# Side work of a fused attention and expert kernel: roots, masks and weights to GpSimd, scalings to ScalarE, the last block in another order

### What is the reference?

```
x = x + norm(attention(norm(x)))
x2 = norm(x)
score = sigmoid(x2 @ gate_w);  biased = score + bias
group = sum of the two largest biased of each 8 experts
keep the 4 best groups of 8;  pick the 6 largest biased in them
weight = 2.5 * score / sum of picked scores
x = x + norm(sum over picked e of weight_e * ffn_e(x2) + shared_ffn(x2))
```

### What was edited?

The Newton steps leave VectorE: GpSimd takes the inverse root with four small operations (a power of -0.5 among them). ScalarE scales the normed tokens. The score is a hyperbolic tangent plus one, so that no reciprocal of 256 elements is left, and the factor 2.5 moves into the experts. The best two of each group come from one instruction for eight maxima per group. GpSimd adds the bias, masks the groups, and multiplies keys and weights. In `last_quad` SyncE loads the weights, ScalarE stores the shared results, GpSimd stores the rows and computes nothing but two roots, and the shared product is on VectorE; the maxima are taken over the earlier keys first.

```diff
 def quad_steps(n):
     if n == QUADS - 2:
-        offsets = dict(y=(-11, -11, -10, -10, -9, -9), x1=(-8, -8, -7, -7, -6, -6),
-                       x2=(-4, -3), logit=(-2,), select=(-1, -1, 0, 0, 1, 1, 2), key=(4,))
-    elif i == 0:
-        offsets = dict(y=(-10, -9, -7, -6, -4, -3), x1=(-2, 0, 1, 3, 4, 6),
-                       x2=(8, 9), logit=(48,), select=(50, 52, 54, 56, 58, 60, 62), key=(64,))
...
+        norms = dict(y=(-11, -11, -10), y_rstd=(-9,), y_add=(-8, -8), x1=(-7, -7, -6), x1_rstd=(-5,), x1_apply=(-4, -4), x2=(-3, -2))
+        scores = dict(logit=(-1,), biased=(0,), groups=(0, 0, 1, 1, 2, 2), mask=(3,), top=(4, 4), chosen=(5,), key=(6,), total=(6,), weight=(7,))
     else:
+        at = 17 if i else 0
+        norms = dict(y=(-10, -9, -8), y_rstd=(-6,), y_add=(-3, -2), x1=(-1, 0, 1), x1_rstd=(3,), x1_apply=(5, 6), x2=(8, 9))
...
+        at = 68 if i else 46
+        scores = dict(logit=(0,), biased=(2,), groups=(4, 5, 6, 7, 8, 9), mask=(11,), top=(13, 14), chosen=(16,), key=(18,), total=(18,), weight=(20,))
...
-X_STEPS, X_POOL_STEPS = (37, 38, 39, 40, 42, 43, 45, 46, 47), (54, 55, 62, 63)
-PASS_STEPS = (84, 88, 92, 96, 100, 104, 106)
+X_STEPS = dict(x=(35, 36, 37, 38, 39), x_rstd=(41,), x_apply=(43, 44, 45, 46))
+PASS_STEPS = (92, 95, 98, 101, 104, 107)
...
+VECTOR_STAGES = stages_by_step(("x", "y", "y_add", "x1", "groups", "top", "total", "pass"))
+SCALAR_STAGES = stages_by_step(("x_apply", "x1_apply"))
+POOL_STAGES = stages_by_step(("x_rstd", "y_rstd", "x1_rstd", "biased", "mask", "chosen", "weight"))
...
+def inverse_root(pool, link, kept, mv, rstd, shift, done):
+    tiles = rstd.shape[1]
+    work = kept.work[:, 0:tiles]
+    link(pool.tensor_tensor(work, mv[:, :, 1], kept.eps[:].broadcast_to([P, tiles]), ALU.add))
+    link(pool.tensor_tensor(rstd, work, kept.half[:].broadcast_to([P, tiles]), ALU.pow))
+    link(pool.tensor_tensor(work, mv[:, :, 0], rstd, ALU.mult))
+    if shift.shape[1] == tiles:
+        last = pool.tensor_tensor(shift, kept.zero[:].broadcast_to([P, tiles]), work, ALU.subtract)
...
+    last.then_inc(done, 1)
...
+            def group_stage(n, i):
+                if i < 4:
...
+                    for g in range(GROUPS_R):
+                        of = slice(8 * g, 8 * g + 8)
+                        last = dve.max(kept.spare[:, i, of], kept.biased[:, i, of])
                     link(last)
+                elif i == 4:
+                    link(dve.tensor_reduce(kept.group_score[:], by_group(kept.spare)[:, :, 0:2], AX.X, ALU.add))
                 else:
+                    best_groups(dve, link, settled, kept).then_inc(penalty_done, 1)
...
+            def x_apply(b, i):
+                if i == 0:
+                    act.wait_ge(x_rstd, b + 1)
+                for t in (2 * i, 2 * i + 1):
+                    act.activation(xw[:, t], xw[:, t], ACT.Identity, bias=kept.x_shift[:, t:t + 1], scale=kept.x_rstd[:, t:t + 1]).then_inc(applied, 1)
...
+            def add_bias(n):
+                pool.wait_ge(score_done, n + 1)
...
+                pool.tensor_tensor(kept.biased[:], kept.score[:], kept.bias[:].unsqueeze(1).broadcast_to([P, 4, EXPERTS]), ALU.add).then_inc(biased_done, 1)
+
+            def mask_groups(n):
+                pool.wait_ge(penalty_done, n + 1)
+                pool.tensor_tensor(by_group(kept.biased), by_group(kept.biased), kept.penalty.unsqueeze(2).broadcast_to([P, 4 * GROUPS_R, 8]),
+                                   ALU.add).then_inc(masked, 1)
...
+            def chosen(n):
+                pool.wait_ge(picked_done, n + 1)
+                pool.tensor_tensor(pairs(kept.biased[:]), pairs(kept.picked[:]), kept.order_of(n), ALU.mult).then_inc(key_done, 1)
+                pool.tensor_tensor(kept.spare[:], kept.score[:], kept.picked[:], ALU.mult).then_inc(product_done, 1)
...
@@ last_quad
             for n in range(LAST):
-                sp.dma_start(xs[:, n], x2t_rows[n]).then_inc(xs_in[n], 16)
-            store_weights(LAST - 1)
...
+                sp.dma_start(xs[:, n], x2t_rows[n]).then_inc(xs_in[(n + 1) // 2], 16)
+            for n in range(EARLY // LOADS):
+                sp.dma_start(w_early[:, n * LOADS:(n + 1) * LOADS],
+                             consts["expert_w"][n * LOADS:(n + 1) * LOADS].rearrange("e p n -> p e n")).then_inc(w_in[n], 16)
...
             gate_up(0)
             gate_up(1)
+            transpose_x2()
             down(0)
-            transpose_x2()
+            logits()
             gate_up(2)
-            logits()
...
-            for n in range(EARLY // LOADS):
-                act.dma_start(w_early[:, n * LOADS:(n + 1) * LOADS],
-                              consts["expert_w"][n * LOADS:(n + 1) * LOADS].rearrange("e p n -> p e n")).then_inc(w_in[n], 16)
-            activated(0)
-            activated(1)
+            gate_tanh(0)
+            x1_apply()
+            gate_tanh(1)
+            x2_copies()
             shared_out(0)
-            x2_copies()
-            activated(2)
-            logit_exp()
+            logit_tanh()
+            gate_tanh(2)
             shared_out(1)
...
+            def shared(n):
+                dve.wait_ge(tanh_done, n + 1)
+                dve.scalar_tensor_tensor(a[:, n % 2], th[:, n % 2], 1.0, gate_ps[n % 2][0:FF], ALU.add, ALU.mult).then_inc(a_done, 1)
...
+                dve.scalar_tensor_tensor(h[:, n % 2], a[:, n % 2], 0.5, up_ps[n % 2][0:FF], ALU.mult, ALU.mult).then_inc(h_done, 1)
...
+            early, late = kept.keys[:, 0:SLOTS + 2 * P], kept.keys[:, 2 * P:]
+            for i in range(SLOTS // 8):
+                largest(kept.first, early, i)
+                if i == 2:
+                    shared(1)
+            link(dve.tensor_copy(late[:, 0:SLOTS], kept.first[:]))
...
@@ shared_out, last_quad, on ScalarE
+                for u, t in enumerate(QUAD_FIRST[n % 2]):
+                    act.wait_ge(y_read, 2 * n + u + 1)
+                    act.dma_start(token_rows(y_rows, n, t, slice(0, HID)), y[:, n % 2, 2 * u:2 * u + 2]).then_inc(y_out[n % 2], 16)
...
@@ experts
-                dve.scalar_tensor_tensor(h[:, j % 2], a[:, j % 2], 0.5, up, ALU.mult, ALU.mult).then_inc(h_done, 1)
+                dve.scalar_tensor_tensor(h[:, j % 2], a[:, j % 2], 0.5 * SCALE, up, ALU.mult, ALU.mult).then_inc(h_done, 1)
```

More of the change, by code:

```diff
@@ L152, with stages_by_step @@
 V_AT = {u: n for n, u in enumerate([u for u in MISC_ORDER if u[0] == "v"])}
-X_STATS, SELECT_STAGES = 9, 7
-X_STEPS, X_POOL_STEPS = (37, 38, 39, 40, 42, 43, 45, 46, 47), (54, 55, 62, 63)
-PASS_STEPS = (84, 88, 92, 96, 100, 104, 106)
-def stages_by_step():
+X_STEPS = dict(x=(35, 36, 37, 38, 39), x_rstd=(41,), x_apply=(43, 44, 45, 46))
+PASS_STEPS = (92, 95, 98, 101, 104, 107)
+def stages_by_step(names):
     stages = {}
[L161 to L165, removed]
+    for b in range(B):
+        if b + 1 < B:
+            for name, steps in X_STEPS.items():
+                for i, s in enumerate(steps):
+                    if name in names:
+                        stages.setdefault(b * BATCH_STEPS + s, []).append((name, b + 1, i))
+        if b and "pass" in names:
+            for i, s in enumerate(PASS_STEPS):
+                stages.setdefault(b * BATCH_STEPS + s, []).append(("pass", b - 1, i))
     for n in range(QUADS - 1):
-        for kind in ("y", "x1", "select"):
-            for i, s in enumerate(quad_steps(n)[kind]):
-                stages.setdefault(s, []).append((kind, n, i))
-    return stages
-VECTOR_STAGES = stages_by_step()
-X_APPLIED = {b * BATCH_STEPS + s: (b + 1, i) for b in range(B - 1) for i, s in enumerate(X_POOL_STEPS)}
+        for name, steps in quad_steps(n).items():
+            for i, s in enumerate(steps):
+                if name in names:
+                    stages.setdefault(s, []).append((name, n, i))
+    return stages
+VECTOR_STAGES = stages_by_step(("x", "y", "y_add", "x1", "groups", "top", "total", "pass"))
+SCALAR_STAGES = stages_by_step(("x_apply", "x1_apply"))
+POOL_STAGES = stages_by_step(("x_rstd", "y_rstd", "x1_rstd", "biased", "mask", "chosen", "weight"))
 def quad(a, i):
@@ L226, in norm_stage @@
[L226 to L250, removed]
-    else:
[L252 to L257, removed]
@@ L260, in select_stage @@
[L260 to L263, removed]
-    if i == 0:
[L265 to L294, removed]
@@ new lines, in shift_of, with order_of, tiles_of, pairs @@
+    def shift_of(self, n):
+        b, half = divmod(n, 2)
+        return quad(self.shift[:, b * NT:(b + 1) * NT].unsqueeze(2), half)
+    def order_of(self, n):
+        b, half = divmod(n, 2)
+        return quad(self.order[:, b * NT:(b + 1) * NT].unsqueeze(2), half).broadcast_to([P, 2, 2, EXPERTS])
+def tiles_of(n):
+    return [t + k for t in QUAD_FIRST[n % 2] for k in range(2)]
+def pairs(a):
+    return a.rearrange("p (q t) n -> p q t n", t=2)
+def by_group(a):
+    return a[:].rearrange("p t (g n) -> p (t g) n", g=GROUPS_R)
@@ new lines, in inverse_root @@
```

(303 more changed lines are left out.)

208 lines of the change are left out of this document (78 added, 130 removed).

### What does the profiler show before the change?

The page is one execution under the profiler, slowest core; times in us unless marked ns, Lnnn a source line. Parts: engine busy times, 40 slices in busy tenths (PEclk is TensorE's granted clock), DMA queues, the critical chain, the costliest instruction groups (busy, mean ns, idle before and its releaser), DMA issues. The chain is left out here.

```text
span 2295.6 us, 34616 instructions
## 1 busy us (share of the span) xinstructions
PE 1975.1 (86%) x12006; PEld 1665.4 (73%) x12006; DVE 1519.2 (66%) x3309; ACT 1127.6 (49%) x2548; POOL 1303.5 (57%) x989
## 2 busy tenths in 40 slices
PE   3899999998898899989988899988988998378950
PEld 2788888877787788878777788777877886246740
DVE  1467666687777777788677876877687777441216
ACT  1455565655554456555545556555554554032213
POOL 6676774846465566655565648464745642144543
PEclk9999999999998999999989999999999999585555
DMA  4000000001100100001100000010001000637226
GB/s 158 15 24 19 6 19 6 19 7 45 51 19 5 38 5 24 6 29 33 56 1 15 28 6 24 14 39 33 19 6 38 15 1 28 255 140 251 48 36 220
DMA packets 69931, 103.35 MB, mean 45 GB/s; under 512 B 10374, under 2 KB 50772, under 8 KB 68736
## 3 DMA queue, kind: packets, MB, share of 16 engines
q1 hardware_dynamic: 57744, 76.62, 10.2%
q0 software_dynamic: 6816, 11.41, 2.3%
q10 hardware_dynamic: 5200, 13.11, 1.5%
HBM read 73.47 MB, written 30.04 MB: 45 GB/s over the span
## 5 line engine op out<-in xcount | busy, mean ns | idle before, releaser
L570 PE MATMUL s_ps<-kT,q 128*128 128x512 f32 (+3 forms) x2304 | 606.5, 382 | 22.7 <-ACT probs L891 21.2
L776 DVE TENSOR_TENSOR pT<-t_ps,pT 128x512 fp32r<-128x512 f32 (+3 forms) x768 | 400.7, 549 | 237.1 <-ACT pT L902 235.3
L891 ACT ACTIVATE probs<-s_ps,neg_max 128x640 f32<-128x640 f32 (+7 forms) x512 | 381.0, 744 | 219.0 <-DVE neg_max L763 217.6
L570 PEld LDWEIGHTS s_ps<-kT,q 128*128 128x128 f32 x2304 | 413.7, 197 | 68.3 <-ACT probs L891 28.7
L595 PE MATMUL av_ps<-pT,v 128*128 128x512 f32 x1728 | 454.0, 411 | 0.0
L763 DVE TENSOR_REDUCE neg_max<-s_ps 128x1 f32<-128x640 f32 (+7 forms) x512 | 384.6, 751 | 73.9 <-PE s_ps L570 63.8
L1014 POOL TENSOR_TENSOR rope<-raw,sinT 64x512 f32<-64x512 f32 x320 | 412.2, 1288 | 24.6
L902 ACT ACTIVATE pT<-t_ps 128x512 fp32r<-128x512 f32 (+3 forms) x768 | 348.4, 490 | 143.6 <-PE t_ps L580 137.5
L1011 POOL TENSOR_TENSOR cosed<-raw,cosT 128x512 f32<-128x512 f32 x160 | 206.6, 1291 | 326.7 <-ACT raw L863 317.0
L580 PE MATMUL t_ps<-k_ident,probs 128*128 128x128 f32 x2304 | 342.2, 275 | 49.2 <-DVE pT L776 39.6
L595 PEld LDWEIGHTS av_ps<-pT,v 128*128 128x128 f32 x1728 | 329.9, 198 | 64.4
(11 more groups left out here) (181 smaller groups left out, 2105.1 us busy)
## 6 DMA issues: line engine op xcount, KB each, us to landing
w_early<-in_expert_w ACTq DMA_DIRECT2D x5, 2560.0 KB, 26.8
w_staged<-in_wpack SPq DMA_DIRECT2D x47, 256.0 KB, 2.9
w_staged<-in_wpack SPq DMA_DIRECT2D x16, 512.0 KB, 3.7
w_early<-sums SPq DMA_DIRECT2D x16, 512.0 KB, 8.8
e_w_late<-in_expert_w SPq DMA_DIRECT2D x3, 2560.0 KB, 20.0
k_xw<-in_x SPq DMA_DIRECT2D x4, 1024.0 KB, 6.3
k_xb<-in_x SPq DMA_DIRECT2D x4, 1024.0 KB, 6.9
sums<-y POOLq DMA_DIRECT2D x4, 1024.0 KB, 7.3
```

Of the source, the lines that this page charges most:

```text
L570: last = pe.matmul(out, q[:, macro % 2, a, h, int(big)], kT[:, g % 2, s, lo:hi], start=(n == 0), stop=(n == 2))
L776: dve.tensor_tensor(lo, t_ps[n % 2][:, 0:count * P].rearrange("p (j n) -> p j n", n=P), hi.bitcast(F32), ALU.subtract).then_inc(t_lo, 1)
L891: act.activation(probs[:, r % 3, 0:width], s_ps[:, r % 2, 0:width], ACT.Exp, bias=neg_max[:, r % 16:r % 16 + 1], accum_out=row_sum[:, r % ...
```

### How fast was the old version?

| | |
|---|---|
| time, median of 3 | 2303.7 us (2296.81 to 2303.93) |
| profiled execution | 2297.4 us, span 2295.6 us |
| TensorE busy | 1975.1 us (86%) |
| VectorE busy | 1519.2 us (66%) |
| GpSimd busy | 1303.5 us (57%) |
| ScalarE busy | 1127.6 us (49%) |
| mean granted TensorE clock | 0.911 |

### Did it help?

Run time went down by 6.1%.

The changed kernel took 2157.2 us (median of 4, 2155.44 to 2158.23) against 2300.3 us before in the same series: ratio 0.9386, 95% interval 0.9373 to 0.9399. It is 143 us faster; 2260 us was predicted, and the range ended at 2225 us.

A forecast was written before the change was run, and what follows sets the result against it. The prediction took TensorE to set the pace through attention, with the last block straight on the path. It summed 2303.7 - 23 (attention) - 20 (last block) to about 2260 us, range 2225 to 2284 us.

The forecast's parts named there:

- both places of the gain: Attention, with lighter VectorE side work, 23 us; and the last block, straight on the path, 20 us.
- the floor: Attention: TensorE's idle share of 4.0% in the first 490 us, against 8.3% in the next two stretches of 540 us.
- a ceiling of 55 us: Attention after the first 490 us: the most that lighter side work could return, about 55 us.
- About 200 us were to go and 30 to come: VectorE's side work: about 200 us leaves, perhaps 30 us of narrow maxima is added.
- two give-backs: Last block: VectorE computes eight shared-expert products, about 11 us; ScalarE's stores wait for weights in flight, the key copy behind them.
- The strongest way to slower: Attention: GpSimd waits for VectorE, delaying rotary sums 2 to 3 us at 36 places, about 90 us; slower 0.06.
- The experts' chain of scatters: Experts behind the last block: chained scatters, claimed not to change.

### Why was the prediction wrong?

The direction was right and both places of the gain were named; the size was missed by far, mostly at one step.

The step that failed: the prediction took TensorE's idle share in the first 490 us as the floor, made a ceiling of 55 us of it for attention, and counted 23 us, "under half", because VectorE was busy only three quarters of the time. (Its own shares, 8.3 and 4.0% of 1375 us, give some 59 us; that slip is not what failed.) Attention gained 104.3 us up to its last row, as follows.

- **The idle time came back in full.** TensorE's idle time in attention fell from 134.5 to 72.0 us, by 62.5 us, to 4.1% of the stretch: the very share that was taken as the floor. A share of three quarters says nothing of whether an engine holds another up. In the 32 rows with most of the selection VectorE was busy 102.3 of 138.2 us, three quarters there too, and TensorE was idle 17.6 us: the selection ran in pieces of 0.9 to 6.2 us, the subtraction or sum that TensorE needed next stood behind such a piece, and TensorE takes its work in order. Behind the longest of them it waited 5.19 us.
- **The clock was left out.** The stalls looked at were followed by a lower granted clock: behind the wait of 5.19 us it was 0.50 for 5 us, and with Newton's steps back on VectorE it was 0.53 for 5 us behind a wait of 3.07 us, where twelve matmuls took 5.17 us instead of 2.90. In attention the mean clock went from 0.97 to 0.99, and TensorE's busy time for the same matmuls fell by 41.8 us. The sum had idle time alone, so the ceiling itself was too low.
- **The quantity of VectorE's work was about right.** About 200 us were to go and 30 to come; VectorE's busy time in attention fell by 183.5 us (1381.35 to 1197.85). What was wrong is what such a microsecond is worth: 104.3 / 183.5, 0.57 of one, and not the 23 / 170 that the prediction used.

The main cause of the outcome is VectorE's relief in attention, and both halves of it count. With Newton's steps alone put back on VectorE the kernel took 2219.9 us, 62.6 us more than changed; with the selection alone put back, 2204.1 us, 46.8 us more. Up to the last row of attention the two runs lost 61.2 and 43.3 us in their traces, together 104.5 us, against the 104.3 us that the change gained there. That the two add up so closely is partly luck: their losses are 75 us of TensorE's idle time and 30 us of its busy time, the gain 62.5 and 41.8 us; they put 166.6 of the 183.5 us back on VectorE; and no run had both back, or the scalings that ScalarE took. The prediction had named Newton's steps by their busy time; what they cost beside GpSimd was in the trace of before, where the instructions of a step took 392 to 574 ns on average in attention, by line, and 160 ns in the last block with GpSimd idle.

The last block: 30 us less two give-backs, 20 us, was forecast; it became 32.2 us shorter. The mechanism was right: with the weight loads issued by ScalarE again the kernel took 2179.0 us, 21.8 us more. Of the two give-backs the first hardly showed: ScalarE's stores cost it 1 us a pair to issue and once 2.24 us of waiting for an earlier store; the copy of the keys was not held. The second came at its size, 10.9 us of shared products on VectorE, but three of the eight fell into waits that VectorE had in any case. The other five, 7 us, stood among its selection, where TensorE waited for VectorE 4.1 us in three places. What they cost the block by themselves was not tried.

The strongest way to slower, GpSimd holding back the rotary sums while it waits for VectorE, did not occur: TensorE waited for them 0.4 us in all. A likely reason, not tried, is that GpSimd's part of a root is short and its turn comes mostly two steps or more behind VectorE's statistics. The experts' chain of scatters stayed, as forecast (230.2 and 232.4 us).

### What carries over to other kernels?

Where one engine paces a kernel in order, read its stalls by place and not by shares over a stretch: a helper busy 75% of the time can be the limit where a long piece of its side work stands ahead of what the pacing engine needs, and the stall was paid twice here, as idle time (62.5 us) and as a lower TensorE clock behind it (most of 41.8 us). Chains of tiny VectorE instructions beside a busy GpSimd cost two to four times their own length here; give them to GpSimd itself if it has room, and cut what stays into pieces shorter than the slack of the pacing engine. Large loads belong in the queue of an engine that has nothing to do after them.

### What did the hardware show that was not expected?

GpSimd's power of -0.5 on four elements a partition takes 1.0 us, its other operations on four elements 0.2 us. Groups of the changed kernel by line and shape (busy us, mean ns):

```profile
L240 POOL TENSOR_TENSOR k_y_rstd<-k_work,k_half 128x4 f32<-128x4 f32 x7 | 7.2, 1023 | 0.5
...
L239 POOL TENSOR_TENSOR k_work<-k_y_mv,k_eps 128x4 f32<-128x4 f32 x7 | 1.4, 204 | 8.3 <-DVE k_y_mv L688 8.3
```

The four operations of a root are thus about 1.6 us there, where two of the three steps of Newton's chain on VectorE, with GpSimd's rotary work beside it, took 3 us. VectorE's subtraction that reads PSUM was not slowed by GpSimd: the one of 512 columns averaged 684 ns in attention, and takes 0.69 us where GpSimd is idle, at the end of attention. And the issue of five loads of 2560 KB each held the issuing engine for some 32 us, on SyncE (32.58 us) as on ScalarE (31.58 us).
